# Graph attention on one core: zero-degree terms on TensorE, batched divisors and full last tile in the last layer, contiguous masks in the second

### Which function is being tuned?

```python
    # layer 2
    adj = adj + jnp.eye(n)
    scores = jax.nn.leaky_relu(e1[:, :, None] + e2[:, None, :], negative_slope=0.2)
    scores = jnp.where(adj > 0, scores, NEG_INF)
    attn = jax.nn.softmax(scores, axis=-1)
    ...
    # layer 3: 4 heads of 64 features
    h = (x @ W).reshape(n, HEADS, C)
    e = jax.nn.leaky_relu(s_src[:, None, :] + s_dst[None, :, :], NEG_SLOPE)
    e = jnp.where((adj > 0.5)[:, :, None], e, MASK_VAL)
    alpha = jax.nn.softmax(e, axis=0)
    out = jnp.einsum('ijh,ihc->jhc', alpha, h).reshape(n, HEADS * C) + bias
    ...
    x = _layernorm(x + out, axis=-1)   # the same around every layer
```

### What does the change do?

In the last layer the zero-degree terms leave GpSimd's part of the sweep. GpSimd splits the sum of all nodes into three bf16 parts once, as rows 0 to 2 of each head's 32 rows. VectorE marks the zero degrees of a chunk in bf16 (`no_neighbour`), and TensorE adds mark times parts behind each transpose; the divisor of such a node is 2708. The degrees of a chunk are transposed and inverted once a chunk instead of once a pair. The normalisation itself runs on ScalarE, with minus mean times inverse deviation as bias. A pair uses one of two PSUM banks in turn. After the last step, VectorE scales and adds the first of the three last pairs, and ScalarE scales the other two. The last source tile takes part with all 128 rows, of which 108 are zeros in `proj3` and `g3`. At the sweep's start ScalarE makes the first mask before it spreads the degree weights, scales tile 0 and copies the node sums. GpSimd's bias additions move from the projection behind the barrier. In layer 1's sweep the mask is written in contiguous order and read with stride 2, where it was read contiguously and written with stride.

```diff
@@ -479,12 +481,14 @@
             load(eng, dst[0:TAIL, T - 1, :], src[(T - 1) * R:N, :], s)
-        def pair_at(n, first):
-            c, t = divmod(n, T)
-            if c and t >= first and (t - first) % 4 == 0 and (t - first) // 4 < DT // 2:
-                return (c - 1) * DT // 2 + (t - first) // 4
-            return None
+        BACK_AT = [(1 + v // (DT // 2)) * T + 3 + 4 * (v % (DT // 2)) for v in range((CW - 1) * DT // 2)]
+        def due(n, steps):
+            return BACK_AT.index(n - steps) if n - steps in BACK_AT else None
+        def tiles3(c):
+            return range(c * DT, min((c + 1) * DT, T))
         LAST = range((CW - 1) * DT // 2, T // 2)
...
@@ -837,27 +841,33 @@
                 positive_added(k)
-            for q, t in enumerate(ORDER):
-                if q == 6:
-                    for k in range(batch_end(CH - 2), T):
-                        positive_added(k)
-                pool.wait_ge(projs[2][0], q + 1)
+            for k in range(batch_end(CH - 2), T):
+                positive_added(k)
+            arrive(pool, "pool")
+            maxima(1, H3)
+            all_here(pool, "pool")
+            for t in range(T):
                 x = xnat[0:kp(t), t, :]
...
             link.count += T
-            arrive(pool, "pool")
-            maxima(1, H3)
-            all_here(pool, "pool")
+            pool.wait_ge(pool_link, link.count)
             pool.wait_ge(sum_ok, 2)
-            for v in (*range(LAST[0]), LAST[-1]):
-                pool.wait_ge(fin_zz, min(v, LAST[0]) + 1)
-                for nr, ts in pair_parts(v):
-                    for g in range(ts.start, ts.stop):
-                        z = zz3[0:nr, g, :].unsqueeze(2).to_broadcast([nr, H3, C3])
-                        link(G.tensor_tensor(zt3[0:nr].rearrange("p (h c) -> p h c", h=H3), z,
-                                             sum_bc[0:nr].rearrange("p (h c) -> p h c", h=H3), ALU.mult))
-                        link(G.tensor_tensor(xnat[0:nr, g, :], xnat[0:nr, g, :], zt3[0:nr], ALU.add))
-                pool.sem_inc(fin_zero, 1)
+            rest = sum_bc
+            for q in range(3):
+                part = no_neighbour[:, q * D:(q + 1) * D]
+                link(G.tensor_copy(part, rest))
+                if q < 2:
+                    link(G.tensor_tensor(t3[:, q, :], rest, part, ALU.subtract))
+                    rest = t3[:, q, :]
+            by_head = lambda a: a.rearrange("p (h c) -> p h c", h=H3)
+            for q in range(3):
+                part = no_neighbour[:, q * D:(q + 1) * D]
+                row = by_head(ident)[:, :, q:q + 1].to_broadcast([P, H3, C3])
+                link(G.tensor_tensor(by_head(sum_parts if q == 0 else part), by_head(part), row, ALU.mult))
+            for q in range(1, 3):
+                link(G.tensor_tensor(sum_parts, sum_parts, no_neighbour[:, q * D:(q + 1) * D], ALU.add))
+            pool.sem_inc(parts_ok, 1)
         def pe_project(pe, i, wcat, cols, between=None):
...
@@ -1168,13 +1178,29 @@
             pe_project(pe, 2, wcat3, D + 2 * H3)
+            def degrees_back(c):
+                if c:
+                    pe.wait_ge(fin_scaled, c * DT // 2)
+                for i, g in enumerate(tiles3(c)):
+                    ins = PE.transpose(bank(6, 2)[:, i * P:(i + 1) * P], rawT3[:, 2, g % DT * R:(g % DT + 1) * R], ident)
+                ins.then_inc(fin_deg, 1)
+            def feature_back(out, g, k):
+                f, nodes = slice(k * P, (k + 1) * P), slice(g % DT * R, (g % DT + 1) * R)
+                PE.transpose(out[:, f], rawT3[:, k, nodes], ident)
+                return PE.matmul(out[:, f], no_neighbour[:, nodes], sum_parts[:, f], start=False, stop=True, skip_group_check=True)
             def backs(v):
-                if v:
-                    pe.wait_ge(fin_scaled, v)
+                pe.wait_ge(fin_dd, v // (DT // 2) + 1)
+                if v >= 2:
+                    pe.wait_ge(fin_scaled, v - 1)
                 for i, g in enumerate((2 * v, 2 * v + 1)):
-                    for k in range(RAW3):
-                        ins = PE.transpose(bank(6 + i)[0:kp(g), k * P:(k + 1) * P], rawT3[:, k, g % DT * R:g % DT * R + kp(g)], ident)
+                    out = bank(6 + v % 2)[:, i * D:(i + 1) * D]
+                    for k in range(RAW3 - 1):
+                        ins = feature_back(out, g, k)
                 ins.then_inc(back_ps, 1)
+            rows3 = lambda t: kp(t) if t < T - 1 else R
             def halves(c):
...
@@ -1190,8 +1216,8 @@
                     for q in range(P // DQ):
-                        ins = PE.matmul(bank(h + v)[q * DQ:(q + 1) * DQ, 0:w], proj3[0:kp(t), t, h * C3 + q * DQ:h * C3 + (q + 1) * DQ],
-                                        PM3[0:kp(t), n % 3, h + q * DQ // C3, v * BANK:v * BANK + w], start=False, stop=t == T - 1,
+                        ins = PE.matmul(bank(h + v)[q * DQ:(q + 1) * DQ, 0:w], proj3[0:rows3(t), t, h * C3 + q * DQ:h * C3 + (q + 1) * DQ],
+                                        PM3[0:rows3(t), n % 3, h + q * DQ // C3, v * BANK:v * BANK + w], start=False, stop=t == T - 1,
                                         skip_group_check=True)
...
@@ -1209,33 +1235,34 @@
                     for h in range(H3):
-                        ins = PE.matmul(bank(4 + v)[h * DQ:(h + 1) * DQ, 0:w], g3[0:kp(t), t, h, :],
-                                        PM3[0:kp(t), n % 3, h, v * BANK:v * BANK + w], start=False, stop=t == T - 1, skip_group_check=True)
+                        ins = PE.matmul(bank(4 + v)[h * DQ:(h + 1) * DQ, 0:w], g3[0:rows3(t), t, h, :],
+                                        PM3[0:rows3(t), n % 3, h, v * BANK:v * BANK + w], start=False, stop=t == T - 1, skip_group_check=True)
                 return ins
...
                 degrees(n).then_inc(l3_mm, 1)
-                v = pair_at(n, 3)
-                if v is not None:
+                if c and t == 1:
                     pe.wait_ge(l3_read, RAW3 * c)
-                    backs(v)
+                    degrees_back(c - 1)
+                if due(n, 0) is not None:
+                    backs(due(n, 0))
             degrees(UNITS3 - 1).then_inc(l3_mm, 1)
             features(UNITS3 - 1, 0)
-            pe.wait_ge(fin_scaled, LAST[0])
             pe.wait_ge(l3_read, RAW3 * (CW - 1) + 1)
-            for i, g in enumerate(LAST_TILES):
-                ins = PE.transpose(bank(6, 2)[:, i * P:(i + 1) * P], rawT3[:, 2, g % DT * R:(g % DT + 1) * R], ident)
-            ins.then_inc(tail_ps, 1)
+            degrees_back(CW - 1)
             features(UNITS3 - 1, 2)
-            for k in range(RAW3 - 1):
-                pe.wait_ge(l3_read, RAW3 * (CW - 1) + k + 2)
-                for g in LAST_TILES:
-                    ins = PE.transpose(turned_back(g)[:, k * P:(k + 1) * P], rawT3[:, k, g % DT * R:(g % DT + 1) * R], ident)
-                    if k and g % 2:
-                        ins.then_inc(tail_ps, 1)
+            pe.wait_ge(l3_read, RAW3 * (CW - 1) + 2)
+            pe.wait_ge(fin_dd, CW)
+            for g in LAST_TILES:
+                feature_back(turned_back(g), g, 0)
+            pe.wait_ge(l3_read, RAW3 * CW)
+            for g in LAST_TILES:
+                ins = feature_back(turned_back(g), g, 1)
+                if g % 2:
+                    ins.then_inc(tail_ps, 1)
         def act_project(act, i, between={}):
...
@@ -1571,10 +1598,11 @@
             all_here(act, "act")
-            for nr, ts in FULL:
-                ins = S.copy(g3[0:nr, ts], smalls[0:nr, 5, 0:H3 * T].rearrange("p (h t) -> p t h", h=H3)[:, ts].unsqueeze(
-                    3).to_broadcast([nr, ts.stop - ts.start, H3, DQ]))
-            ins.then_inc(l3_g, 1)
+            def degree_weights():
+                for nr, ts in FULL:
+                    ins = S.copy(g3[0:nr, ts], smalls[0:nr, 5, 0:H3 * T].rearrange("p (h t) -> p t h", h=H3)[:, ts].unsqueeze(
+                        3).to_broadcast([nr, ts.stop - ts.start, H3, DQ]))
+                ins.then_inc(l3_g, 1)
             act.wait_ge(const_ok, 1)
...
@@ -1608,40 +1636,60 @@
                     S.copy(rawT3[:, k, 0:wide(c)], bank(2 * k, 2)[:, 0:wide(c)]).then_inc(l3_read, 1)
-            def scaled(v):
-                act.wait_ge(fin_dd, v + 1)
-                if v:
-                    act.wait_ge(ln_var, LN3 + v)
+            def scaled(v, there, out, src):
+                act.wait_ge(fin_dd, min(v // (DT // 2), CW - 1) + 1)
+                act.wait_ge(there, v + 1 if v < LAST[0] else v + 1 - LAST[0])
+                if 0 < v <= LAST[1]:
+                    act.wait_ge(ln_var, LN3 + min(v, LAST[0]))
                 for i, g in enumerate((2 * v, 2 * v + 1)):
...
                     for h in range(H3):
-                        ins = S.activation(t3[0:nr, i, h * C3:(h + 1) * C3], bank(6 + i)[0:nr, h * C3:(h + 1) * C3], ACT.Copy,
-                                           scale=dd3[0:nr, g, h:h + 1])
+                        f = slice(h * C3, (h + 1) * C3)
```

(161 more changed lines are left out.)

### Where does the old version spend its time?

The page is one execution under the profiler, slowest core; times in us unless marked ns, Lnnn a source line. Parts: engine busy times, 40 slices in busy tenths (PEclk is TensorE's granted clock), DMA queues, the critical chain, the costliest instruction groups (busy, mean ns, idle before and its releaser), DMA issues.

```text
span 2164.1 us, 28370 instructions
## 1 busy us (share of the span) xinstructions
PE 2065.0 (95%) x10803; PEld 1161.8 (54%) x10803; DVE 1640.1 (76%) x2575; ACT 953.4 (44%) x1479; POOL 123.9 (6%) x161
## 2 busy tenths in 40 slices
PE   7999999899999999999999999999999998999996
PEld 3555665344444455555555534456899973433243
DVE  4665557797889776443778887886699876989998
ACT  2222225788989888564222210001312136644442
POOL 0000000000000000000001010000011030001011
PEclk9999999899999999999999999999999999999997
DMA  7666644455555555743000034442100005333231
GB/s 232 209 212 196 203 149 195 170 192 185 194 190 184 197 174 164 238 136 96 0 1 0 0 88 128 119 128 63 53 1 1 1 4 208 101 97 93 75 87 42
DMA packets 124648, 260.13 MB, mean 120 GB/s; under 512 B 14644, under 2 KB 54122, under 8 KB 121930
## 3 DMA queue, kind: packets, MB, share of 16 engines
q1 hardware_dynamic: 106185, 228.95, 33.5%
q10 hardware_dynamic: 18324, 29.34, 3.6%
HBM read 217.66 MB, written 40.59 MB: 119 GB/s over the span
## 4 chain that ended last, share of the span: by engine, by line
PE 66%; DVE 22%; ACT 6%; issue 3%; DMA 2%; SPq 0%; POOL 0%; DVEq 0%; ACTq 0%
PE banks L1079 19%; PE banks L1164 9%; PE banks L982 9%; PE banks L1130 8%; DVE arena L2271 6%; PE banks L1193 5%; PE banks L971 3%; PE banks L1212 3%; DVE arena L1787 2%; PE banks L1023 2%; ACT arena L1338 2%; PE banks L885 2%; DVE arena L1868 1%; DVE arena L1971 1%; DVE arena L1972 1%
## 5 line engine op out<-in xcount | busy, mean ns | idle before, releaser
L1079 PE MATMUL banks<-arena 128*128 128x512 f32 (+2 forms) x1512 | 583.3, 544 | 18.0 <-DVE arena L1868 17.9
L1079 PEld LDWEIGHTS banks<-arena 128*128 128x128 f32 x1512 | 283.0, 190 | 308.9 <-issue 232.0
L1868 DVE TENSOR_TENSOR arena<-arena 128x1536 f32<-128x1536 f32 (+4 forms) x132 | 202.0, 1530 | 147.9 <-ACT arena L1374 129.9
L2271 DVE SCALAR_TENSOR_TENSOR arena<-arena 128x1024 f32<-128x1024 f32 (+3 forms) x264 | 293.3, 1182 | 14.0 <-PE banks L1212 11.3
L1193 PE MATMUL banks<-arena 128*32 128x512 f32 (+3 forms) x2112 | 224.5, 560 | 13.6 <-DVE arena L2271 13.6
L1164 PE MATMUL banks<-arena 128*128 128x129 f32 (+1 forms) x1936 | 222.8, 277 | 3.4 <-DVE arena L2154 3.0
L1164 PEld LDWEIGHTS banks<-arena 128*128 128x128 f32 (+1 forms) x1936 | 219.4, 193 | 7.0 <-DVE arena L2154 3.8
L982 PE MATMUL banks<-arena 128*128 128x512 f32 (+4 forms) x528 | 222.5, 543 | 0.2 <-ACT arena L1279 0.2
L1130 PE MATMUL banks<-arena 128*128 128x512 f32 (+4 forms) x528 | 211.5, 551 | 11.0 <-DVE arena L1963 6.2
L1787 DVE CUSTOM_DVE_ANT_0 arena<-arena 128x2708 f32<-128x2708 bf16 (+1 forms) x66 | 196.2, 2973 | 1.6 <-DMA arena<-e_rows 1.4
L1374 ACT ACTIVATE arena<-arena 128x1536 f32<-128x1536 f32 (+4 forms) x132 | 170.6, 1293 | 56.7 <-DVE arena L1850 56.4
(11 more groups left out here) (243 smaller groups left out, 2227.7 us busy)
## 6 DMA issues: line engine op xcount, KB each, us to landing
arena<-hw_rows SPq DMA_DIRECT2D x126, 384.0 KB, 3.1
arena<-adj_T SPq DMA_DIRECT2D x126, 256.0 KB, 3.2
arena<-in_adj SPq DMA_DIRECT2D x17, 1354.0 KB
arena<-in_adj SPq DMA_DIRECT2D x42, 512.0 KB
adj_T<-arena ACTq DMA_DIRECT2D x63, 256.0 KB, 2.2
arena<-adj_T SPq DMA_DIRECT2D x84, 192.0 KB, 3.0
arena<-in_adj SPq DMA_DIRECT2D x15, 1024.0 KB
arena<-in_adj SPq DMA_DIRECT2D x15, 768.0 KB
```

What stands on the lines that cost most here:

```text
L1079: ins = PE.matmul(bank(2 * (c % 2) + f)[:, 0:wid(c)], hs[0:R, m % 3, h * D + f * P:h * D + (f + 1) * P], weights_of(n)[0:R, h, 0:wid(c)], ...
L1868: V.tensor_tensor(e, e, a, ALU.mult).then_inc(s["p_ok"], 1)
L2271: V.scalar_tensor_tensor(PM3[0:k, n % 3, h, 0:w], r3_bc[0:k, h, c * WW:c * WW + w], smalls[0:k, 4, h * T + t:h * T + t + 1], mask3[0:k, n ...
```

### How fast was the old version?

| what | before |
|---|---|
| time, median of 3 executions (lowest, highest) | 2158.88 us (2158.82, 2167.82) |
| the profiled execution's own time / span | 2165.79 us / 2164.1 us |
| TensorE busy over the span | 2065.0 us (95%) |
| VectorE busy / ScalarE busy / GpSimd busy | 1640.1 / 953.4 / 123.9 us |
| 1800 to 1900 us: TensorE / VectorE / ScalarE busy | 94.43 / 90.55 / 67.57 us |
| 1960 to 2050 us: TensorE / VectorE / ScalarE busy | 88.05 / 89.13 / 39.42 us |
| 2100 to 2130 us: TensorE / VectorE / ScalarE busy | 24.65 / 29.62 / 14.19 us |
| granted TensorE clock from 2130 us to the end | 0.65 of full speed |
| normalising instruction of the last layer (L2257), 256 features | median 414 ns, 22 of them |
| start of the sweep, pieces of the chain in turn | 0.37 us sums copied (L1258), 0.96 us scaling (L1584), 1.04 us (L1591) and 1.04 us (L1598) mask passes, then VectorE |
| GpSimd's additions in the projection (L846) | 22 of 750 ns |
| TensorE's idle time in layer 1's products (L1130) that a VectorE instruction of the masks (L1963) ended | 6.2 us, 9 times |

### Faster or slower?

Faster: a run takes 1.5% less time than it did.

The kernel after takes 2129.74 us in the median (2125.69 to 2131.22, 4 executions), beside 2160.27 us of before on the same chip: a ratio of 0.9853, with a 95% interval of 0.9837 to 0.9868. Run again later it took 2128.78 us, a ratio of 0.9851.

The account below looks back on a forecast made before the run. In the last layer's sweep TensorE was taken to bound chunk 0, VectorE chunks 1 and 2. Gains of 6 + 6 + 5 + 2 + 7 = 26 us, cut a little for TensorE's pace, gave 2135 us, range 2122 to 2148.

Parts of the forecast that it names:

- the sum of 26 us: Whole kernel: 6 for chunk 1, 6 chunk 2, 5 tail, 2 start of the sweep, 7 layer 1.
- The masks: Layer 1 and layer 0's end: contiguous masks take about half of 1.296 us; TensorE waits only at own tiles; 7 us.
- Chunk 1: Last layer's sweep: VectorE's 23.74 us per four steps relieved, leaving chunk 1 close to TensorE's own pace; 6 us.
- Chunk 2 and the tail: Last layer: VectorE loses divisors and normalisation in chunk 2, 6 us; zero-degree terms and ScalarE's share shorten the tail, 5 us.
- the 2 us of the batch: Last layer's sweep: work of about 2 us added to VectorE once a chunk, set against 8 us removed per chunk.
- The start of the sweep: Last layer: first mask made earlier, two ScalarE passes and the scaling leave the chain if broadcast rows have landed; 2 us.
- harmless beside TensorE-bound work: Start of the last layer's sweep: GpSimd's 22 additions now made there run beside TensorE-bound work; no cost counted.
- The strongest way to the other side: GpSimd's additions and ScalarE's passes delay VectorE and masks every step, mask time unchanged: about 2166 us; slower given 0.02.

### Why was the prediction right, and where its parts were off?

The time forecast was 2135 us in a range of 2122 to 2148, and 2129.74 us was measured. The direction and the sum hold, but the sum of 26 us is made of terms that miss in both directions, so that it came out near is in part luck.

The main cause of the measured gain is VectorE work taken off the chain at two places: 11 to 12 us in and ahead of layer 1 from the mask written contiguously (390 instead of 1296 ns), and 12 us in chunk 2 and the tail of the last layer, where VectorE's work for a pair of node tiles shrank and GpSimd's beside it was gone. The larger part of these 12 us, 7, goes with the zero-degree terms, the rest with the divisors and the normalisation. A third part, 5 to 7 us, is the granted clock. The start of the last layer gained some 8 us and chunk 0 gave 7 to 8 of them back.

The masks: 7 us were forecast on the reading that TensorE waits only at a chunk's own tiles. With the mask change alone the kernel took 2149.49 us beside 2162.49, and layer 1's sweep lasted 220.5 us instead of 230.0; put back alone in the kernel after, the old mask cost 7.8 us. The mask came to less than a third of its time where a half was assumed, and the wait total of 6.2 us put down to a mask step understated it: with a slow mask the chain also ran through the landing of strips and VectorE's own masks behind them. How much of the rest is late refilling of the strips' buffers, which wait for the mask too, was only argued.

The last tile as 128 rows isn't in the sum at all; it was left at nothing without a reason. That is the term that was missing. Put in alone it makes the kernel before faster by 0.26% (2153.8 us beside 2158.8), and with the 20 rows back the kernel after takes 2139.84 us, 7 us more by the ratios. A 20-row step brings the granted clock to 0.79 of full speed in the 16 us around a chunk's start, with TensorE busy all the time. The trace before had this to read: 0.89 and 0.79 in those windows, and 0.65 from 2130 us on.

Chunk 1: 6 us were forecast from VectorE's period of 23.74 us against TensorE's 20.6 and about 1 of transposes. The period did fall to 21.6 us, as reckoned, but chunk 1 lost only 3.8 us, from 124.3 to 120.5. With the 128 rows alone it lost 2.3, and with everything but the 128 rows it lost nothing (125.0 us). So VectorE's relief, which the 6 us were for, was worth 1.5 us at most. The step that failed is to take the period of the steps with pairs for the whole chunk: TensorE's own work, 22 steps of 5.16 us, the transposes of four pairs and the opening of banks, fills 120 us, as the kernel after shows, and the steps before the first pair had run at 5.15 us already.

Chunk 2 and the tail: 6 and 5 us were forecast, and together 15.6 came, or 12.0 without the 3.6 of the full tile. These 12.0 are 7.9 in chunk 2 (86.5 to 78.6 us up to the last step's degree products) and 4.1 in the tail behind it (22.1 to 18.0 us). The period fell by 2.45 us a pair, where 2 were reckoned before the 2 us of the batch. But its parts weren't those reckoned: the normalisation was worth 0.57 us a pair, not about 1, and GpSimd's zero-degree terms, not counted at all in the sweep, were worth 1.14 us a pair. With the zero-degree terms left out, the kernel before took 2153.97 us beside 2161.11, 6 to 7 us less.

The start of the sweep: 2 us were forecast for ScalarE's order. With the scaling and one of the two mask passes put back on the chain the kernel after took 2130.19 us against 2128.78, so 1.4 us, within the spread; the second pass was not put back. The traces show more than 2 us there for another reason. From the last projection's first product to VectorE's first STT it is 49.2 us in before, 46.3 in the kernel before with 128 rows, whose clock didn't fall there, and 38.3 in the kernel after. The 8.0 us between the last two are 2.2 in the projection, 3.1 at the maximum over partitions, and 2.8 in ScalarE's order. The first two follow GpSimd's 22 bias additions, which left the projection: with them put back the projection is longer again, and the maximum waits 3.08 us. What was called harmless beside TensorE-bound work, those additions in chunk 0, was not: they stretch VectorE's STT from 1275 to 1749 ns, VectorE becomes the bound, and chunk 0 takes 7.9 us longer. With the additions back in the projection the kernel took 2130.77 us, the same. With the bias folded into the projected features, which needs no additions, and VectorE's idle wait gone, it took 2122.11 us, 6.7 us less than the kernel after on the same chip.

The strongest way to the other side, in which GpSimd's additions delay VectorE, was real with 8 us, but the mask instruction did get faster, so the sum never came near 2166 us.

What stays open: how the remaining 3 to 4 us of chunk 2 and the tail divide between the divisors made once a chunk and ScalarE's share of the last pairs; neither was undone alone. The gap of 0.67 us on VectorE, which the trace puts down to nothing visible, was not explained. Nor was the clock that fell to 0.94 or 0.95 in the last projection in three of five traces with GpSimd's additions there and in none of nine without.

### What carries over to other kernels?

Read the granted clock in the windows where a loop meets its remainder tile: with 20 of 128 rows a busy TensorE still lost clock here, and zeros in the missing rows were cheaper than the short step. Read it also in the stretches that the change should leave alone, since a single profiled execution can lose clock there by itself. Work moved to GpSimd isn't free beside a VectorE with two-input instructions, even where VectorE has slack of only a few tenths of a microsecond a step; look for an algebraic way to drop it (a bias under weights that sum to one) before moving it about. Where an engine's period bounds some steps of a stretch, reckon the other engine's total over the whole stretch before counting the difference as a gain.

### What did the runs show of the hardware?

- GpSimd and VectorE slow each other: the additions of 128x256 took a median 1710 ns beside VectorE's STT, 724 ns in the projection, and the STT 1749 instead of 1275 ns. The Trainium skill's page "SBUF — State Buffer", section "SBUF: two separate sides", says that VectorE instructions with two SBUF inputs and GpSimd instructions lock the same port pair for a whole instruction; the rows agree in that both sides lose: in 38 us VectorE finished 24 STT with the additions and 30 without.
- A mask of 512 columns, f32 to uint8, took 1296 ns with output bytes that alternate between two halves of a row 1354 bytes apart, and 390 ns with the input read in steps of two words and the output in order.
- A TensorE that is busy all the time came down to half its clock behind products over 20 rows (0.79 in both 16 us windows around a chunk's start; 16 products took 3.41 us instead of 1.72), and stayed at 1.00 there with 128 rows of which 108 are zero.
- A maximum over partitions on GpSimd started 3.08 us after its input was there when additions had run ahead of it, and 0.15 us after it when GpSimd had been idle for 20 us. Why the additions leave this wait behind them no run shows.
